# The start of a cross-attention kernel: one branch nested, first K copies ahead of the mask pieces, first maximum split by another engine

## The chip, the cores and the metric

The kernel runs on one NeuronCore of a Trainium2 chip. The metric is the device time of one execution in microseconds (us). Engines are named as in the profile: PE is TensorE (PEld its weight loads), DVE is VectorE, ACT is ScalarE, POOL is GpSimd, SP is SyncE, which here only starts transfers. SPq, ACTq and POOLq rows are transfers being issued by those engines.

## What is computed

Grouped-query cross-attention over 8 batches: 256 queries, 1601 keys, 32 query heads in 8 groups of 4, head size 8, then the output product, the residual and a layer norm.

```python
q = hidden_state @ Wq + bq
k = encoder_hidden_state @ Wk + bk
v = encoder_hidden_state @ Wv + bv
...
scores = jnp.einsum('bkgld,bksd->bkgls', q, k) * scale
scores = scores + encoder_attention_mask[:, :, None, :, :]
attn = jax.nn.softmax(scores, axis=-1)
out = jnp.einsum('bkgls,bksd->bkgld', attn, v)
...
x = out + hidden_state
...
return (x - mu) * jax.lax.rsqrt(var + EPS) * gamma + beta
```

The mask that is passed in holds only zeros. The kernel finds that out at run time.

## The kernel before

**Tiling.** Work goes by pairs of key-value heads, 4 pairs in a batch, 32 in all. For each pair there are two passes over the scores. The first finds each row's maximum: 32 *chunks*, each two matmuls of PE (L580, of 48 rows by 128 into a bank `PM`) and one `tensor_reduce` of DVE (L951 or L966) over them. There are two `PM` banks, so the matmuls of chunk n+2 wait until DVE has reduced chunk n. The 16 maxima per row are put together (`neg_max`, L957), written as three bf16 terms (`split_max`, four small operations into `max_part`), turned by PE (`turn_max`, L607), copied by DVE to `max_rows` (L991), and sent by two transfers of POOL (`load_max`, L1071) into three rows of `q_op`. With these rows in place the second pass makes scores less their maximum (L654), ACT takes their exponent (L893), and PE multiplies by V (L662).

**Q and K as bf16 terms.** Each of Q and K is projected in float32 (L552, L563), moved out by ACT with its bias (`take_q`, `take_kv`), and split by DVE into three bf16 parts (`split`, L307: cast, subtract, cast, subtract; K in two halves of the keys, h 0 and h 1). Transfers then copy the parts into the row groups of `q_op` and `k_op`. For the first pair these are `load_first_q` and `load_first_k`. Each of them copies for one head u of the pair, and waits for the parts through `q_split` and `k_split`. The first chunk waits for all copies of Q and for both heads' copies of K's half 0.

**The start.** Weights and biases come over ACT's queue; `xT`, the context and half of the mask of batch 0 over SP's; the other mask half over POOL's. POOL scales Q's bias into `bqs_sb`, then zeroes `v_all` and `v_op`, then issues the Q copies of head 1. All of this is in program order on POOL.

**The mask flags.** ACT sums the absolute mask of batch 0 (`scan_half`), and then 14 *pieces* for the other batches (`scan_piece`, 800 KB each, a ring of five buffers). PE adds the sums over partitions (`sum_over_partitions`, L638), ACT leaves a flag in `flag` (`take_flag`), and PE loads it and branches. `first_part` holds the first pair's 32 chunks and `LEAD_FIRST` = 6 *lead chunks* of the second pair; `second_part` holds lead chunks 6 and 7 and everything after. Each exists twice, with and without the mask. The first flag chooses a `first_part`, and both join behind it; then the second flag chooses a `second_part`. `LEAD_FLAG` is the lead chunk ahead of which PE sums the second flag, `FIRST_TURN` the one ahead of which it turns the first maximum. In `first_part` a spare matmul into `PO` (`keep_clock`, L744) follows each chunk.

**Order.** After the start, the order of all work is a string of letters per slot (`ORDER`), the same before and after.

Of the kernel before, what the change touches and what calls it, by code (L numbers as in the profile page):

```python
# [38 lines left out]
PAIRS = KVH // 2  # L39
# [19 lines left out]
FIRST_TURN = 3  # L59
# [3 lines left out]
LEAD_FLAG, LEAD_FIRST = 3, 6  # L63
# [119 lines left out]
def build(nc, xT, xN, ctxT, maskN, maskT, wq, bq, wkv, bkv, wo, bo, gamma, beta, out):  # L183
    ctx = ExitStack()
    with ctx:
# [68 lines left out]
        q_weights_loaded = sem("q_weights_loaded")  # L254
        kv_weights_loaded = sem("kv_weights_loaded")
        out_weights_loaded = sem("out_weights_loaded")
# [8 lines left out]
        first_q_pool_loaded = sem("first_q_pool_loaded")  # L265
        first_k_loaded = [sem(f"first_k_loaded{h}") for h in range(2)]
# [92 lines left out]

        early = probs[:].rearrange("p r j l -> p (r j l)")  # L360
# [18 lines left out]
        def load_first_k(eng, h, which):  # L379

            a, e = ((0, 2 * MB), (2 * MB, S))[h]
            for row, _, n in reversed(TERM_GROUPS):
                eng.wait_ge(k_split, 4 * h + PART_STEP[n - 1])
                for u in which:
                    eng.dma_start(k_op[0][TILE * u + row:TILE * u + row + n * HD, a:e],
                                  k_part[64 + u * HD:64 + (u + 1) * HD, 0:n, a:e]).then_inc(first_k_loaded[h], 16)
# [3 lines left out]
        def _(sp):  # L390
# [64 lines left out]
            load_first_k(sp, 0, (0, 1))  # L455
            load_first_k(sp, 1, (0,))
            load_piece(sp, 4)
# [24 lines left out]
            sp.wait_ge(first_q_pool_loaded, 6 * 16)  # L482
            for h in range(2):
                sp.wait_ge(first_k_loaded[h], 6 * 16)
# [48 lines left out]
        def _(pe):  # L533
# [78 lines left out]
            def first_chunk(k, with_mask):  # L612
# [3 lines left out]
                if k in (0, MCH // 2):  # L616
                    pe.wait_ge(first_k_loaded[c // 2], 6 * 16)
                if k == 0:
                    pe.wait_ge(first_q_loaded, 6 * 16)
                    pe.wait_ge(first_q_pool_loaded, 6 * 16)  # L620
                if with_mask and k == 0:
# [194 lines left out]
        def _(act):  # L816
# [93 lines left out]
            for dst, src in ((wq_sb, wq), (bq_sb, bq)):  # L910
                act.dma_start(dst[:], src).then_inc(q_weights_loaded, 16)
            for dst, src in ((wkv_sb, wkv), (bkv_sb, bkv)):
                act.dma_start(dst[:], src).then_inc(kv_weights_loaded, 16)
            act.wait_ge(kv_weights_loaded, 32)
            act.wait_ge(consts_ready, 3)
            for n, (kind, k) in enumerate(PROJECTION):
                if kind == "Q":
                    take_q(0, k, PX[n % 3], n)
                    if k == 1:
                        scan_half(1)  # L920
                elif kind == "KV":
                    take_kv(k, PX[n % 3], n)
                    if k == 3:
                        scan_half(0)
                        load_piece(act, 2)
                        load_piece(act, 3)
                    elif k > 0:
                        load_piece(act, k - 1)
                elif kind == "FLAG":
                    take_flag(LT, 0, PX[n % 3], n)  # L930
                else:
                    take_v(0, k, PX[n % 3], n)
            load_first_k(act, 1, (1,))
# [12 lines left out]
        def _(dve):  # L946
# [77 lines left out]
            reduce_pair(0, MCH - 1)  # L1024
            for k in range(FIRST_LEAD):
# [17 lines left out]
        def _(pool):  # L1043
            def load_mask_half(b):
                pool.dma_start(mask_sb[:, 1, :], maskN[b, P:2 * P, :]).then_inc(mask_loaded[1], 16)

            def split_max(pair, p):

                pool.wait_ge(max_done, pair + 1)
# [163 lines left out]
```

## Time and profile before

| | us |
|---|---|
| median of three runs | 1132.78 (1130.06 to 1134.5) |
| the profiled execution's own time | 1133.63 |
| span in its trace | 1131.7 |
| PE, DVE, ACT, POOL busy | 1086.9, 991.4, 971.5, 261.2 |
| mean granted TensorE clock | 0.966 |

The span is from the first to the last instruction of the trace. The busy times are sums over the whole span, in which the start of some 70 us weighs little. PE is busy for 96% of the span, but in the page's row of 40 slices the granted clock stands at half in the second and third, from 28 to 85 us.

### The profile page before, as it was taken

To read this page: it belongs to the slowest core of one execution; us is meant where nothing else is said; L and a number is where in the kernel's file an instruction comes from. 1 tells how busy PE (TensorE), PEld (TensorE's weight loads), DVE (VectorE), ACT (ScalarE), POOL (GpSimd) and SP (SyncE) were. 2 spreads that over 40 slices of the span, in tenths; PEclk is the share of its full clock that TensorE was granted. 3 is DMA by queue.
4 is the path that set the end of the run, shared out by engine and by line. 5 is a ranking of instruction groups with operands and counts; after the bars stand their busy time and mean duration, and the time that the engine had idled before them with its cause. 6 is when DMAs were issued, how large, how long until landed. Compare 5 with 4: busy or idle time off the path is not lost.

```text
span 1131.7 us, 27312 instructions
## 1 busy us (share of the span) xinstructions
PE 1086.9 (96%) x10956; PEld 369.7 (33%) x10956; DVE 991.4 (88%) x1177; ACT 971.5 (86%) x1852; POOL 261.2 (23%) x446
## 2 busy tenths in 40 slices
PE   4979999999999999999999999999999999998995
PEld 2113333333333333333333333333333333332332
DVE  5979999999999999989999999999999899999901
ACT  4648899888998899978998889988998889988993
POOL 4000510144003410135101531045101351012000
PEclk8559999999999999999999999999999999999997
DMA  8850142202421023111522024210331112220000
GB/s 280 315 163 12 20 139 68 45 15 50 125 50 44 19 68 113 50 43 19 154 53 45 17 50 124 51 42 21 86 115 38 34 23 84 52 46 20 2 2 11
DMA packets 50067, 76.54 MB, mean 68 GB/s; under 512 B 8729, under 2 KB 42641, under 8 KB 49937
## 3 DMA queue, kind: packets, MB, share of 16 engines
q1 hardware_dynamic: 45320, 63.91, 21.1%
q0 software_dynamic: 3392, 7.08, 1.8%
q10 hardware_dynamic: 1224, 3.75, 1.0%
q8 instruction: 90, 1.47, 0.5%
q14 instruction: 41, 0.33, 0.1%
HBM read 56.07 MB, written 2.10 MB: 51 GB/s over the span
## 4 chain that ended last, share of the span: by engine, by line
PE 86%; DVE 8%; issue 3%; DMA 1%; ACT 1%; ACTq 0%; POOL 0%; POOLq 0%; DVEq 0%; SPq 0%
PE PO L662 38%; PE PX L654 20%; PE PM L580 19%; PE PX L563 4%; DVE peaks L966 4%; DVE peaks L951 3%; PE PX L704 2%; PE PX L552 1%; PE PX L683 1%; ACT probs L893 1%; DMA bkv_sb<-in_bkv 1%; DMA k_op<-k_part 1%; PE PX L574 1%; PE PM L607 0%; PE PX L694 0%
## 5 line engine op out<-in xcount | busy, mean ns | idle before, releaser
L966 DVE TENSOR_REDUCE peaks<-PM 128x2 f32<-128x802 f32 x992 | 924.3, 986 | 61.8 <-PE PM L580 54.1
L893 ACT ACTIVATE probs<-PX 128x512 f32<-128x512 f32 (+1 forms) x1664 | 886.5, 595 | 63.6 <-PE PX L654 57.3
L662 PE MATMUL PO<-probs,v_op 128*32 128x256 f32 x6656 | 517.7, 391 | 0.2
L580 PE MATMUL PM<-k_op,q_op 48*128 48x401 bf16 (+1 forms) x2048 | 364.7, 346 | 21.6 <-DVE peaks L966 9.8
L654 PE MATMUL PX<-q_op,k_op 51*128 51x512 bf16 (+1 forms) x1664 | 348.6, 386 | 0.3
L662 PEld LDWEIGHTS PO<-probs,v_op 128*32 128x32 f32 x6656 | 139.0, 108 | 223.1 <-issue 155.7
L580 PEld LDWEIGHTS PM<-k_op,q_op 48*128 48x128 bf16 x2048 | 101.2, 94 | 266.4 <-DVE peaks L966 112.6
L654 PEld LDWEIGHTS PX<-q_op,k_op 51*128 51x128 bf16 (+1 forms) x1664 | 115.1, 95 | 185.3 <-ACT probs L893 165.4
L1083 POOL TENSOR_TENSOR att<-oq_sb,recip 128x128 f32<-128x128 f32 x32 | 12.9, 402 | 425.4 <-DVE recip L997 425.4
L1053 POOL CAST max_part<-neg_max 128x16 bf16<-128x16 f32 x32 | 6.4, 199 | 266.8 <-DVE neg_max L957 266.8
L563 PE MATMUL PX<-ctxT_sb,wkv_sb 128*128 128x400 f32 (+1 forms) x128 | 52.5, 538 | 1.5 <-DMA bkv_sb<-in_bkv 1.5
L1071 POOL DMA_DIRECT2D q_op<-max_rows x64 | 38.5, 603 | 66.7 <-DVE max_rows L991 66.6
L997 DVE RECIPROCAL recip<-oq_sb 128x16 f32<-128x16 f32 x32 | 7.8, 244 | 36.7 <-ACT oq_sb L869 36.7
L828 ACT ACTIVATE vk_f<-PX,bkv_sb 128x400 f32<-128x400 f32 (+1 forms) x32 | 19.0, 595 | 20.2 <-PE PX L563 20.2
L951 DVE TENSOR_REDUCE peaks<-PM 128x2 f32<-128x800 f32 (+1 forms) x32 | 28.9, 984 | 6.0 <-PE PM L580 6.0
L852 ACT ACTIVATE pieces<-pieces 128x1601 f32<-128x1601 f32 x14 | 21.5, 1534 | 10.9 <-DMA pieces<-in_maskN 8.6
L563 PEld LDWEIGHTS PX<-ctxT_sb,wkv_sb 128*128 128x128 f32 x128 | 22.8, 196 | 19.5 <-ACT probs L893 4.8
L552 PE MATMUL PX<-xT_sb,wq_sb 128*64 128x256 f32 x128 | 18.9, 423 | 5.7 <-DMA bq_sb<-in_bq 5.7
L311 POOL TENSOR_TENSOR vk_f<-vk_f,k_part 64x800 f32<-64x800 f32 (+1 forms) x14 | 23.9, 1706 | 1.1
L316 POOL TENSOR_TENSOR k_part<-vk_f,k_part 64x800 bf16<-64x800 f32 (+1 forms) x14 | 22.4, 1602 | 1.1
L744 PE MATMUL PO<-q_op 48*128 48x512 bf16 x32 | 20.1, 629 | 0.0
L1076 POOL COPY v_op<-v_all 128x208 f32<-128x208 f32 x33 | 11.9, 365 | 31.9 <-issue 25.7
(77 smaller groups left out, 347.2 us busy)
## 6 DMA issues: line engine op xcount, KB each, us to landing
ctxT_sb<-in_ctxT SPq DMA_DIRECT2D x24, 400.0 KB, 6.2
pieces<-in_maskN SPq DMA_DIRECT2D x10, 800.5 KB, 8.0
maskT_sb<-in_maskT SPq DMA_DIRECT2D x8, 896.0 KB, 6.7
mask_sb<-in_maskN POOLq DMA_DIRECT2D x8, 800.5 KB, 6.7
mask_sb<-in_maskN SPq DMA_DIRECT2D x8, 800.5 KB, 4.5
maskT_sb<-in_maskT SPq DMA_DIRECT2D x8, 640.0 KB
k_op<-k_part SPq DMA_DIRECT2D x62, 75.0 KB
ctxT_sb<-in_ctxT SPq DMA_DIRECT2D x8, 401.0 KB, 8.4
```

The source lines that it names most:

```text
L311: ops.tensor_tensor(src, src, part[:, 0, :], ALU.subtract).then_inc(step, 1)
L316: ops.tensor_tensor(part[:, 2, :], src, part[:, 1, :], ALU.subtract).then_inc(step, 1)
L552: last = nc.tensor.matmul(bank[half * KVH * HD:(half + 1) * KVH * HD, 0:L], lhsT=wq_sb[:, kt, 2 * half + k, :], rhs=xT_sb[:, kt, :], start ...
L563: last = nc.tensor.matmul(bank[:, 0:n], lhsT=wkv_sb[:, kt, :], rhs=ctxT_sb[:, kt, c * MB:c * MB + n], start=kt == 0, stop=kt == KT - 1)
L580: return nc.tensor.matmul(out, lhsT=q_op[p][TILE * u:TILE * u + PAD, col:col + P], rhs=k_op[p][TILE * u:TILE * u + PAD, s0:s0 + w], start= ...
L654: nc.tensor.matmul(bank[0:n, :], lhsT=k_op[p][TILE * u:TILE * u + ROWS, st * P:st * P + n], rhs=q_op[p][TILE * u:TILE * u + ROWS, half * H ...
L662: last = nc.tensor.matmul(PO[32 * j:32 * j + VW, 0:L], lhsT=v_op[p][0:n, st, j % 2, w:w + VW], rhs=probs[0:n, ring, j, a:a + L], start=st ...
L704: last = nc.tensor.matmul(bank[:, lt * D:(lt + 1) * D], lhsT=attT[:, lt, kt, :], rhs=wo_sb[:, kt, :], start=kt == 0, stop=kt == KT - 1)
L893: nc.scalar.activation(probs[0:n, (ST * p + st) % PRING, half * 2 + u, :], PX[use % 3][0:n, :], ACT.Exp).then_inc(px_taken, 1)
L951: nc.vector.tensor_reduce(peaks[:, 0, :, g, lt, c], PM[k % 2][:, :, 0:MB + c // 2], axis=AX.X, op=ALU.max)\
L966: nc.vector.tensor_reduce(peaks[:, pair % 2, :, g, lt, c], PM[mod][:, :, 0:MB + 1], axis=AX.X, op=ALU.max)\
L1071: pool.dma_start(q_op[p][TILE * u + PAD:TILE * u + ROWS, :], max_rows[u * n:(u + 1) * n, :])\
```

## The change

The branch on the second flag stands inside the unmasked side of the first, right behind `first_part(False)`; the masked side goes on into a `second_part(True)` of its own, which PE's program now holds twice. `LEAD_FLAG` goes from 3 to 5, `FIRST_TURN` from 3 to 1. The weights and biases have semaphores of their own, and both biases are loaded behind both weights. The first four mask pieces were issued by ACT between its projections' moves; all are issued by SP now, the first two behind its K copies of half 0. The K copies of half 0 were all SP's; head 0 stays with SP, head 1 goes to POOL, behind POOL's Q copies. The first `split_max` is DVE's, right behind `neg_max`. ACT's scan of mask half 1 moves from behind Q's second move to behind K's second. SP loads the next batch's inputs only when the first maxima are in place.

```diff
-FIRST_TURN = 3
+FIRST_TURN = 1
...
-LEAD_FLAG, LEAD_FIRST = 3, 6
+LEAD_FLAG, LEAD_FIRST = 5, 6
...
             load_first_q(sp, 0, first_q_loaded)
-            load_first_k(sp, 0, (0, 1))
-            load_first_k(sp, 1, (0,))
-            load_piece(sp, 4)
+            load_first_k(sp, 0, (0,), first_k_loaded[0])
+            load_piece(sp, 0)
+            load_piece(sp, 1)
+            load_first_k(sp, 1, (0,), first_k_loaded[1])
+            for i in range(2, 5):
+                load_piece(sp, i)
...
             load_slot(0, 2)
+            sp.wait_ge(max_loaded[0], 32)
             load_x(1)
-            sp.wait_ge(max_loaded[0], 32)
+            sp.wait_ge(pads_ready[3], 1)
+            load_slot(0, 3)
             load_maskT(0, 0)
             load_maskT(0, 1)
-            sp.wait_ge(pads_ready[3], 1)
-            load_slot(0, 3)
...
-            pe.wait_ge(q_weights_loaded, 32)
+            pe.wait_ge(q_weights_loaded, 16)
...
-                    pe.wait_ge(kv_weights_loaded, 32)
+                    pe.wait_ge(kv_weights_loaded, 16)
...
             with pe.If(first_mask == 0):
                 first_part(False)
+                pe.wait_ge(px_taken, len(PROJECTION) + 1)
+                go(pe)
+                any_mask = pe.value_load(flag[0:1, 1:2].bitcast(I32))
+                with pe.If(any_mask == 0):
+                    second_part(False)
+                with pe.Else():
+                    second_part(True)
             with pe.Else():
                 first_part(True)
-
-            pe.wait_ge(px_taken, len(PROJECTION) + 1)
-            go(pe)
-            any_mask = pe.value_load(flag[0:1, 1:2].bitcast(I32))
-            with pe.If(any_mask == 0):
-                second_part(False)
-            with pe.Else():
                 second_part(True)
...
-            for dst, src in ((wq_sb, wq), (bq_sb, bq)):
-                act.dma_start(dst[:], src).then_inc(q_weights_loaded, 16)
-            for dst, src in ((wkv_sb, wkv), (bkv_sb, bkv)):
-                act.dma_start(dst[:], src).then_inc(kv_weights_loaded, 16)
-            act.wait_ge(kv_weights_loaded, 32)
-            act.wait_ge(consts_ready, 3)
+            act.dma_start(wq_sb[:], wq).then_inc(q_weights_loaded, 16)
+            act.dma_start(wkv_sb[:], wkv).then_inc(kv_weights_loaded, 16)
+            act.dma_start(bq_sb[:], bq).then_inc(q_bias_loaded, 16)
+            act.dma_start(bkv_sb[:], bkv).then_inc(kv_bias_loaded, 16)
+            act.wait_ge(consts_ready, 2)
...
-                    if k == 3:
+                    elif k == 3:
                         scan_half(0)
-                        load_piece(act, 2)
-                        load_piece(act, 3)
-                    elif k > 0:
-                        load_piece(act, k - 1)
...
             reduce_pair(0, MCH - 1)
+            split_max(dve, nc.vector, 0, 0)
...
-            pool.wait_ge(q_weights_loaded, 32)
+            pool.wait_ge(q_bias_loaded, 16)
...
             load_first_q(pool, 1, first_q_pool_loaded)
+            load_first_k(pool, 0, (1,), first_k_pool_loaded)
             pool.wait_ge(px_taken, len(PROJECTION))
             for p in range(PAIRS):
                 place_v(p, p)
-            split_max(0, 0)
             load_max(0, 0)
```

PE before, at the end of `first_part(False)`: the flag's sum, the turned maximum, lead chunks 3, 4 and 5 (two rows each), and a branch. The names in square brackets are semaphores.

```order
L638 MATMUL PX<-abs_sum,ones 1x16 [waits ones_ready,abs_done,px_taken]
L607 MATMUL PM<-ident_b,max_part 48x128 [waits pm_taken,max_split]
L580 MATMUL PM<-k_op,q_op 128x401 [waits pm_taken]
L580 MATMUL PM<-k_op,q_op 128x401
L580 MATMUL PM<-k_op,q_op 128x401 [waits pm_taken]
L580 MATMUL PM<-k_op,q_op 128x401
L580 MATMUL PM<-k_op,q_op 128x401 [waits pm_taken]
L580 MATMUL PM<-k_op,q_op 128x401
L801 UNCONDITIONAL_BRANCH
```

The first two rows move in the change: the turned maximum to lead chunk 1, the flag's sum to lead chunk 5.

PE before, behind the masked `first_part`, which that branch jumps over: its end, the flag's load and branch, lead chunks 6 and 7, and the first score product.

```order
L803 UNCONDITIONAL_BRANCH
L808 TENSOR_LOAD flag [waits px_taken]
L809 COMPARE_AND_BRANCH
L580 MATMUL PM<-k_op,q_op 128x401 [waits pm_taken]
L580 MATMUL PM<-k_op,q_op 128x401
L580 MATMUL PM<-k_op,q_op 128x401 [waits pm_taken]
L580 MATMUL PM<-k_op,q_op 128x401
L654 MATMUL PX<-q_op,k_op 128x512 [waits max_loaded0,px_taken]
```

These rows, from the load on, follow lead chunk 5 directly in the change.

PE of the change at the same end of `first_part(False)`: the flag's sum, lead chunk 5, the flag's load and branch, lead chunks 6 and 7, and the first score product.

```order
L665 MATMUL PX<-abs_sum,ones 1x16 [waits ones_ready,abs_done,px_taken]
L606 MATMUL PM<-k_op,q_op 128x401 [waits pm_taken]
L606 MATMUL PM<-k_op,q_op 128x401
L832 TENSOR_LOAD flag [waits px_taken]
L833 COMPARE_AND_BRANCH
L606 MATMUL PM<-k_op,q_op 128x401 [waits pm_taken]
L606 MATMUL PM<-k_op,q_op 128x401
L606 MATMUL PM<-k_op,q_op 128x401 [waits pm_taken]
L606 MATMUL PM<-k_op,q_op 128x401
L681 MATMUL PX<-q_op,k_op 128x512 [waits max_loaded0,px_taken]
```

The unconditional branch between lead chunk 5 and the flag's load is gone from this path, and the flag's sum stands two lead chunks nearer to its use.

POOL before, from the last of its Q copies to its first transfers of the maxima: four copies that place V, the split of the first maximum, and two transfers. `px_taken` and `max_done` are what the copies and the split wait for.

```order
L376 DMA q_op<-q_part 8x512 [waits q_split]
L376 DMA q_op<-q_part 8x512
L1076 COPY v_op<-v_all 128x26x8 [waits px_taken]
L1076 COPY v_op<-v_all 128x26x8 x3
L1053 CAST max_part<-neg_max 128x2x8 [waits max_done]
L1055 TENSOR_TENSOR max_rest<-neg_max,max_part 128x16 [waits max_split]
L1058 CAST max_part<-max_rest 128x2x8 [waits max_split]
L1060 TENSOR_TENSOR max_part<-max_rest,max_part 128x2x8 [waits max_split]
L1071 DMA q_op<-max_rows 3x8x128 [waits max_split,max_turned]
L1071 DMA q_op<-max_rows 3x8x128
```

The split leaves POOL in the change, and K copies come in.

POOL of the change, the same stretch:

```order
L398 DMA q_op<-q_part 8x512 [waits q_split]
L398 DMA q_op<-q_part 8x512
L407 DMA k_op<-k_part 8x800 [waits k_split]
L407 DMA k_op<-k_part 16x1x800 [waits k_split]
L407 DMA k_op<-k_part 24x1x800 [waits k_split]
L1084 COPY v_op<-v_all 128x26x8 [waits px_taken]
L1084 COPY v_op<-v_all 128x26x8 x3
L1079 DMA q_op<-max_rows 3x8x128 [waits max_turned]
L1079 DMA q_op<-max_rows 3x8x128
```

Three K copies have come in behind the six Q copies, and the four operations of the split have left.

## Rows read from the trace of the kernel before

**Rows 1.** The page's first line.

```profile
span 1131.7 us, 27312 instructions
```

**Rows 2.** The chain that ended last, its first 80 us: start, length, what.

```profile
2.24 8.61 DMA bkv_sb<-in_bkv
...
10.89 4.75 PE PX L563 x8
...
20.91 7.60 DMA k_op<-k_part
...
29.11 28.87 DVE peaks L951 x32
...
64.24 2.76 issue
```

**Rows 3.** Transfers, first 70 us: queue, count, size each, median us to landing.

```profile
wkv_sb<-in_wkv ACTq DMA_DIRECT2D x1, 128.0 KB, 7.8
...
bq_sb<-in_bq ACTq DMA_DIRECT2D x1, 1.0 KB, 4.5
bkv_sb<-in_bkv ACTq DMA_DIRECT2D x1, 0.5 KB, 8.6
```

**Rows 4.** POOL's timeline: start, length, operation, count, idle before it and releaser.

```profile
5.75 0.26 POOL L1157 TENSOR_SCALAR bqs_sb<-bq_sb 128x2 f32<-128x2 f32 x1 [2.29 <-DMA bq_sb<-in_bq]
...
13.02 3.43 POOL L376 DMA_DIRECT2D q_op<-q_part  x6 [1.58 <-DVE q_f L311]
...
59.27 0.22 POOL L1060 TENSOR_TENSOR max_part<-max_rest,max_part 128x16 bf16<-128x16 f32 x1
61.82 1.26 POOL L1071 DMA_DIRECT2D q_op<-max_rows  x2 [2.33 <-DVE max_rows L991]
```

**Rows 5.** POOL's last two Q copies: durations (ns), starts, landings.

```profile
L376 POOL DMA_DIRECT2D q_op<-q_part x2: 567/576/585, 15.3 to 15.9; - x2
DMA to landing us min/median/max: 1.7/3.1/4.5
```

**Rows 6.** Issues of mask pieces and first K copies, from the timeline.

```profile
15.67 0.34 ACTq L368 DMA_DIRECT2D pieces<-in_maskN  x1
...
16.96 6.90 SPq L385 DMA_DIRECT2D k_op<-k_part  x9
...
39.32 4.06 SPq L368 DMA_DIRECT2D pieces<-in_maskN  x5
```

**Rows 7.** PE's branches at L801 and the flag's load (min/median/max ns).

```profile
L801 PEldq COMPARE_BRANCH  x2: 98/1968/3838, 21.7 to 62.5; - x2
...
L808 PEldq TENSOR_LOAD <-flag x1: 321/321/321, 66.5 to 66.5; - x1
```

**Rows 8.** PE's timeline around the second flag.

```profile
60.00 0.21 PE L638 MATMUL PX<-abs_sum,ones 128*1 128x16 f32 x2
...
62.48 0.52 PE L580 MATMUL PM<-k_op,q_op 48*128 48x401 bf16 x2 [0.61 <-DVE peaks L966]
67.00 0.85 PE L580 MATMUL PM<-k_op,q_op 48*128 48x401 bf16 x4 [4.00 <-issue]
```

**Rows 9.** DVE's timeline: K's second split, and around the first maximum.

```profile
19.84 0.58 DVE L309 CAST k_part<-vk_f 64x801 bf16<-64x801 f32 x1 [0.17 <-DVE k_part L316]
...
58.00 0.22 DVE L957 TENSOR_REDUCE neg_max<-peaks 128x16 f32<-128x64 f32 x1
58.50 2.79 DVE L966 TENSOR_REDUCE peaks<-PM 128x2 f32<-128x802 f32 x3 [0.28 <-DVE neg_max L957]
...
67.55 8.42 DVE L966 TENSOR_REDUCE peaks<-PM 128x2 f32<-128x802 f32 x9 [3.33 <-PE PM L580]
```

**Rows 10.** ACT's timeline: the end of the last piece's scan.

```profile
55.69 0.18 ACT L852 ACTIVATION_READ_ACCUMULATOR pieces<-pieces 128x1 f32 x1
```

**Rows 11.** Two stretches: busy us (instructions) of PE, PEld, DVE, ACT, POOL; clock.

```profile
67.00:82.40 15.40, 14.91 (x78) 3.08 (x80) 12.31 (x13) 9.46 (x18) 0.00 (x0) 0.50 0.51 134
82.40:97.80 15.40, 14.81 (x168) 4.43 (x164) 14.24 (x17) 12.25 (x23) 0.83 (x4) 0.99 0.18 51
```

More of the change, by code:

```diff
@@ L254, in build @@
         q_weights_loaded = sem("q_weights_loaded")
+        q_bias_loaded = sem("q_bias_loaded")
         kv_weights_loaded = sem("kv_weights_loaded")
+        kv_bias_loaded = sem("kv_bias_loaded")
         out_weights_loaded = sem("out_weights_loaded")
@@ L357, in normalize, with split_max @@
                 ops.tensor_tensor(y_out[:, t, :], z_sb[:, t, :], beta_sb[:], ALU.add).then_inc(ln_step, 1)
+        def split_max(eng, ops, pair, p):
+            eng.wait_ge(max_done, pair + 1)
+            src = neg_max[:, p % 2, :].rearrange("p (u a) -> p u a", u=2)
+            rest = max_rest[:].rearrange("p (u a) -> p u a", u=2)
+            go(eng)
+            ops.tensor_copy(max_part[:, :, 0, :], src).then_inc(max_split, 1)
+            eng.wait_ge(max_split, 4 * pair + 1)
+            ops.tensor_tensor(rest, src, max_part[:, :, 0, :], ALU.subtract).then_inc(max_split, 1)
+            eng.wait_ge(max_split, 4 * pair + 2)
+            go(eng)
+            ops.tensor_copy(max_part[:, :, 1, :], rest).then_inc(max_split, 1)
+            eng.wait_ge(max_split, 4 * pair + 3)
+            ops.tensor_tensor(max_part[:, :, 2, :], rest, max_part[:, :, 1, :], ALU.subtract)\
+                .then_inc(max_split, 1)
+            eng.wait_ge(max_split, 4 * pair + 4)
+            go(eng)
         early = probs[:].rearrange("p r j l -> p (r j l)")
@@ L377, in load_first_q, with load_first_k @@
                                   q_part[a:a + HD, qpart:qpart + 1, :].to_broadcast([HD, n, HALF])).then_inc(loaded, 16)
-        def load_first_k(eng, h, which):
+        def load_first_k(eng, h, which, loaded):
             a, e = ((0, 2 * MB), (2 * MB, S))[h]
@@ L385, in load_first_k @@
                     eng.dma_start(k_op[0][TILE * u + row:TILE * u + row + n * HD, a:e],
-                                  k_part[64 + u * HD:64 + (u + 1) * HD, 0:n, a:e]).then_inc(first_k_loaded[h], 16)
+                                  k_part[64 + u * HD:64 + (u + 1) * HD, 0:n, a:e]).then_inc(loaded, 16)
         @block.sync
@@ L482, in _ @@
             sp.wait_ge(first_q_pool_loaded, 6 * 16)
+            sp.wait_ge(first_k_pool_loaded, 3 * 16)
             for h in range(2):
[L484 removed]
+                sp.wait_ge(first_k_loaded[h], (3 + 3 * h) * 16)
             sp.sem_inc(slot_loaded[0], LOADS)
@@ L931, in _ @@
                 else:
+                    if k == 0:
+                        act.wait_ge(consts_ready, 3)
                     take_v(0, k, PX[n % 3], n)
-            load_first_k(act, 1, (1,))
+            load_first_k(act, 1, (1,), first_k_loaded[1])
             for i in range(PIECES):
@@ L1045, in load_mask_half @@
                 pool.dma_start(mask_sb[:, 1, :], maskN[b, P:2 * P, :]).then_inc(mask_loaded[1], 16)
-            def split_max(pair, p):
-                pool.wait_ge(max_done, pair + 1)
-                src = neg_max[:, p % 2, :].rearrange("p (u a) -> p u a", u=2)
-                rest = max_rest[:].rearrange("p (u a) -> p u a", u=2)
-                go(pool)
-                nc.gpsimd.tensor_copy(max_part[:, :, 0, :], src).then_inc(max_split, 1)
-                pool.wait_ge(max_split, 4 * pair + 1)
-                nc.gpsimd.tensor_tensor(rest, src, max_part[:, :, 0, :], ALU.subtract).then_inc(max_split, 1)
-                pool.wait_ge(max_split, 4 * pair + 2)
-                go(pool)
-                nc.gpsimd.tensor_copy(max_part[:, :, 1, :], rest).then_inc(max_split, 1)
-                pool.wait_ge(max_split, 4 * pair + 3)
-                nc.gpsimd.tensor_tensor(max_part[:, :, 2, :], rest, max_part[:, :, 1, :], ALU.subtract)\
-                    .then_inc(max_split, 1)
-                pool.wait_ge(max_split, 4 * pair + 4)
-                go(pool)
             def load_max(pair, p):
```

12 lines of the change are left out of this document (8 added, 4 removed).

## The prediction

> **What bounds the kernel now.** I read the chain of waits first. Over the whole span the chain lies mostly on TensorE, and there the change touches nothing: the slots' order is the same. All edits lie in the first 70 us, so the chain's first pieces decide [rows 2]. They are, in order: the last bias over ScalarE's queue (issued 2.24, landed 10.85), half of K's projection from 10.89, a copy of K's parts that takes 7.60 us to land (20.91 to 28.51), the first 32 reductions on VectorE without a gap (28.87 us), and then 2.76 us in which nothing runs on the chain, at 64.24. Three of these are waits that the change goes for: the bias, the K copy and the gap.
>
> For the K copy I read who else was on the rings. ScalarE began to issue mask pieces at 15.67, just before SyncE's nine K copies from 16.96 [rows 6]. GpSimd's last two Q copies show what a piece on the rings costs a small copy: the one ahead of it landed in 1.7 us, the one issued at 15.9, just behind the first piece, in 4.5 [rows 5].
>
> For the gap I read the branches by their lines. TensorE's jump from the end of the unmasked first part took 3.838 us, the other branch of that line, which falls through, 0.098 [rows 7]. It starts at 62.5, with lead chunk 5 [rows 8]. The flag's load follows at 66.5 in 0.32 us, and lead chunk 6 at 67.00, so a load and a branch that isn't taken cost 0.5. The scans that feed the flag had ended at 55.87 [rows 10], 4.1 us before its sum at 60.00 [rows 8]. So the gap is the jump, not the flag.
>
> **The change part by part.** I count from the landing of the first chunk's last K copy, L, which is 28.51 before.
>
> *The biases.* Each ScalarE issue takes its turn on the rings. The second place landed at 5.7 (GpSimd's use of Q's bias at 5.75 [rows 4], 4.5 us after its issue [rows 3]), the fourth at 10.85, and the third, `wkv`, 7.8 us after an issue that lies between (1.2 and 2.24, so about 1.7): 9.5. Q's bias now stands third. I take 9.5 for it; bounds 5.7 and 10.85. ScalarE can move Q at 9.8 where it waited until 10.85, so Q's and K's parts come about 1 us earlier. K's first half is split at 19.67 before (0.17 ahead of 19.84 [rows 9]), then at about 18.7.
>
> *What stands behind that bias on GpSimd.* From its use at 5.75 to the end of the memsets behind it, GpSimd needs 5.7 us (13.02 less 1.58 is 11.44 [rows 4]). With the bias at 9.5 it is free at 15.2. Six Q copies take 3.43 us [rows 4], to 18.7, and the three K copies that come in behind them 0.57 each [rows 5]: the last one starts at 19.8. VectorE's split is no longer what it waits for; the queue is.
>
> *The K copy's landing.* SyncE's own three copies stand ahead of the pieces and hardly meet them. GpSimd's last one, at 19.8, falls right behind the pieces that SyncE issues at about 19. The nearest row is the Q copy behind a piece: 4.5. So L is 24.3, a gain of 4.2. Bounds: with Q's bias on time and the rings empty, 18.7 and 1.7 give 20.4, a gain of 8.1; with the 7.6 of the old K copy, 27.4, a gain of 1.1.
>
> *From L to the second part.* Before, lead chunk 6 is reduced at 67.55 [rows 9], L + 39.0, and TensorE is through with chunks 6 and 7 at 67.85 [rows 8], L + 39.3, when the first score product can follow. After: `neg_max` ends at 58.22 [rows 9], L + 29.7, as before. The split's four operations are now on VectorE, no row shows them there, and 128x16 is small. GpSimd needed 1.27 for it (58.22 to 59.49, rows 9 and [rows 4]); nothing is the lower bound, as 0.28 stood idle there anyway [rows 9]. Four at the 0.22 of `neg_max` are 0.9, which I take: L + 30.6, 0.6 later than the 58.50 of before. Then lead chunk 0 (0.93, a third of 2.79 [rows 9]), the copy of the turned maximum (as `neg_max`, 0.22) and five chunks: L + 36.4. The flag is summed behind lead chunk 4's matmuls, at about L + 34.1, moved in 0.5, loaded and branched on in 0.5, all before L + 35.5, when lead chunk 4 frees the bank for chunk 6. So with the jump gone VectorE goes on without a gap: lead chunk 6 is reduced 2.6 earlier against L. Chunk 7's matmuls must now wait for chunk 5's reduction and end at L + 37.0: 2.3 earlier. The score products hang on these, so I take 2.3.
>
> *The maximum's transfers.* Before, GpSimd issued them from 61.82 [rows 4], L + 33.3. The turn now stands two chunks earlier, so they start near L + 32.1 and end near L + 33.3. They wait for nothing from the split on GpSimd, and the next batch's inputs now stay behind them. A landing of 3 us brings the rows at L + 36.3, still ahead of the score product at L + 37. Without that cover each us late would cost a us.
>
> *The pieces.* They start about 3.3 us later than 15.67, but SyncE reached the last five only at 39.32 [rows 6], and it now issues three K copies fewer (0.77 each, [rows 6]) and four pieces more (0.34 each, [rows 6]): about 0.9 earlier. The end of the scans moves by something between -0.9 and +3.3; I take +1, 56.9. The flag's sum comes at 24.3 + 34.1 = 58.4. So it is hidden, with 1.5 us of cover. If that cover goes, TensorE's queue stops at the sum, ahead of lead chunk 5, and VectorE behind it.
>
> *At nothing.* ScalarE's moved scan stands between moves that wait for TensorE; the masked copy of the second part is never run; SyncE's later slot 3 and mask transfers serve slots that begin tens of us later.
>
> **Sum.** 4.2 + 2.3 = 6.5 us. The profiled execution took 1133.63 (span 1131.7 [rows 1], 1.9 around it), 0.85 above the median of the runs shown. 1133.63 - 6.5 is 1127.1; against the median it is 1126.3. I say 1126.5. 0.5% of this kernel is 5.7 us, about what a measurement of it can tell from no change; the edge is at 1127.1.
>
> **The rivals.**
>
> 1. *Q's bias lands early* (it is 1 KB). Then L is 20.4, but the flag's sum would come at 54.5, ahead of the scans' 56.9, and 2.2 is given back: 8.1 + 2.3 - 2.2 = 8.2, so 1124.6. Against it: the third place landed late before.
>
> 2. *The flag becomes the bound.* If the pieces' end slides by 5 us, to 60.9, lead chunk 6 starts 1.2 later, 62.1 instead of 67.00: a gain of 4.9, 1127.9. For it: pieces are large and the rings were busy to the end.
>
> 4. *GpSimd's K copies come later than the old ones*: slower. GpSimd's first Q copy started at 13.02, released by VectorE's subtraction of Q's split, after 1.58 us idle [rows 4]. If each of the three K copies waits 1.58 for VectorE's split of half 1, the last starts at 24.5; with 7.6 to land, L is 32.1, 3.6 later than before, less 2.3: 1.3 slower, 1134.1. It decides from L = 30.8 on. The Trainium skill, SBUF — State Buffer, section "SBUF: two separate sides", has the rule for it: GpSimd can't write a transfer's descriptors while VectorE holds the shared port in one of its faster copy modes, and such a transfer then looks blocked by VectorE. The one wait above agrees with it in direction, behind a subtraction rather than a copy.
>
> 5. *The clock rises earlier.* In the 15.4 us from 67.00 the granted clock was 0.5 and VectorE made 13 reductions; in the next 15.4 at 0.99 it made 17 [rows 11]. Four chunks are 3.7 us. If TensorE's shorter pauses keep the clock at 2.4 GHz, or bring it back at once, that comes on top: 10.2, 1122.6. Against it: the spare matmuls of the first part didn't raise it before.
>
> **How the numbers follow.** Forecast 0.48, rival 1 0.17, 2 0.13, 3 0.08, 4 0.06, 5 0.08. The forecast's own range, from its bounds for the landing and the split, is 1123.5 to 1129.5, and some six tenths of it lie below 1127.1. That gives faster 0.30, and 0.15, 0.04 and 0.08 from rivals 1, 2 and 5: about 0.57. Slower by over 0.5% is part of rival 4, 0.04. The rest, 0.39, is within 0.5%. The range of 1121.5 to 1131.0 takes in rivals 1, 2, 3 and 5 and leaves out the far ends.
>
> **What would show it.** Right: no jump row between the first and second part, a load and a branch of 0.5 us together; VectorE without a gap from the first chunk to lead chunk 7 but for the split; the first chunk released by a K copy from GpSimd at 23 to 25, with GpSimd free at about 15; the scans' end before the flag's sum; the clock's rise moved by about as much as the second part's start. Wrong: a first chunk after 27; TensorE waiting at the flag's sum; a pause of 3 us behind the nested branch; score products that wait for the maximum's transfers.

## The result, and the profile after

The change makes the kernel faster by 4.8 us: 1127.97 us (median of 7 executions, 1126.74 to 1129.03) against 1132.78 (7 executions of the kernel before, 1130.06 to 1135.0). The ratio is 0.9955, interval 0.9943 to 0.9967. The forecast was 1126.5. The profiled execution took 1129.03; its trace has the span on the page's first line, 4.5 less than in [rows 1].

```profile
span 1127.2 us, 27314 instructions
```

The chain of waits of the first 80 us answers to [rows 2] (start, length, what):

```profile
1.73 4.30 DMA bq_sb<-in_bq
...
10.28 4.40 DVE q_part L312
...
20.67 2.66 DMA k_op<-k_part
...
23.94 28.87 DVE peaks L977 x32
...
57.60 0.52 PE PM L606 x2
58.11 3.59 issue
61.70 0.21 PE PX L665 x2
```

The K copy now lands 2.66 us after its start, at L = 23.33, where it took 7.60 and landed at 28.51. The 28.87 us of reductions are the same. The old gap of 2.76 at 64.24 is gone, but two new pieces stand here: a cast of VectorE that takes 4.40 us, and 3.59 us ahead of L665, the sum for the second flag.

The cast first. GpSimd's timeline around it (start, length, operation, count, idle before and releaser):

```profile
9.05 0.26 POOL L1165 TENSOR_SCALAR bqs_sb<-bq_sb 128x2 f32<-128x2 f32 x1 [5.60 <-DMA bq_sb<-in_bq]
...
10.02 4.37 POOL L1169 MEMSET v_op<- 128x1248 f32 x4
14.45 0.43 POOL L1172 MEMSET v_op<- 128x26 f32 x4
15.45 3.75 POOL L398 DMA_DIRECT2D q_op<-q_part  x6 [0.57 <-POOL v_op L1172]
19.19 1.82 POOL L407 DMA_DIRECT2D k_op<-k_part  x3
```

And VectorE's, there and around the first maximum:

```profile
10.28 4.39 DVE L312 CAST q_part<-q_f 128x512 bf16<-128x512 f32 x1 [2.57 <-issue]
...
15.49 0.43 DVE L317 CAST q_part<-q_f 128x512 bf16<-128x512 f32 x1
...
52.83 0.22 DVE L983 TENSOR_REDUCE neg_max<-peaks 128x16 f32<-128x64 f32 x1
53.57 0.17 DVE L369 CAST max_part<-neg_max 128x16 bf16<-128x16 f32 x1 [0.52 <-DVE neg_max L983]
...
54.62 1.00 DVE L992 TENSOR_REDUCE peaks<-PM 128x2 f32<-128x802 f32 x1 [0.17 <-DVE max_part L376]
...
62.41 0.99 DVE L992 TENSOR_REDUCE peaks<-PM 128x2 f32<-128x802 f32 x1 [3.06 <-PE PM L606]
63.99 8.42 DVE L992 TENSOR_REDUCE peaks<-PM 128x2 f32<-128x802 f32 x9 [0.59 <-PE PM L606]
```

Two casts of the same shape and types took 4.39 and 0.43 us. The long one begins inside GpSimd's run of four memsets (10.02 to 14.39) and ends 0.3 after it. It is 4 us lost on the chain: Q's parts, and K's behind them, come late. Lead chunk 6 is reduced at 63.99, 3.56 earlier than in [rows 9].

TensorE around the second flag, to be read beside [rows 8]:

```profile
57.60 0.52 PE L606 MATMUL PM<-k_op,q_op 48*128 48x401 bf16 x2 [0.39 <-DVE peaks L992]
61.70 0.21 PE L665 MATMUL PX<-abs_sum,ones 128*1 128x16 f32 x2 [3.59 <-issue]
...
63.44 0.85 PE L606 MATMUL PM<-k_op,q_op 48*128 48x401 bf16 x4 [1.07 <-DVE peaks L992]
64.08 0.63 PE L681 MATMUL PX<-q_op,k_op 51*128 51x512 bf16 x1
```

The load of the flag and the branches of the line behind it (count, min/median/max ns, first and last start), to be read beside [rows 7]:

```profile
L832 PEldq TENSOR_LOAD <-flag x1: 892/892/892, 62.4 to 62.4; - x1
...
L833 PEldq COMPARE_BRANCH  x2: 63/1860/3657, 63.3 to 1113.5; - x2
```

The branch at 63.3 falls through in 0.063 us. The one of 3.657 is at 1113.5, behind the last matmuls, and the kernel before has its like there (3.739 at 1118.3). The jump between the two parts is gone. The chain calls the 3.59 "issue", as it names no releaser; ScalarE's timeline names it, with the end of the last piece's scan:

```profile
61.42 0.19 ACT L879 ACTIVATION_READ_ACCUMULATOR pieces<-pieces 128x1 f32 x1
```

The scans end at 61.61, where they ended at 55.87 [rows 10], and the sum follows 0.09 later. SyncE's queue shows why the pieces came late:

```profile
14.76 4.44 SPq L398 DMA_DIRECT2D q_op<-q_part  x6
19.24 2.14 SPq L407 DMA_DIRECT2D k_op<-k_part  x3
21.42 1.19 SPq L390 DMA_DIRECT2D pieces<-in_maskN  x2
...
43.09 6.23 SPq L390 DMA_DIRECT2D pieces<-in_maskN  x5
```

The Q copies wait for the long cast's first part, the K copies stand behind them, and the first piece is issued at 21.42 where it was issued at 15.67 [rows 6]: 5.75 later, and the scans end 5.74 later. That the two agree so closely is chance: over the experiments the end follows the first piece only roughly.

The same two stretches as [rows 11], now from the second part's new start:

```profile
63.44:78.84 15.40, 14.90 (x88) 3.19 (x88) 12.75 (x14) 10.06 (x20) 0.00 (x0) 0.57 0.51 154
78.84:94.24 15.40, 14.81 (x169) 4.65 (x169) 14.78 (x19) 12.36 (x24) 0.83 (x4) 1.00 0.53 159
```

The granted clock is 0.57 in the first, where it was 0.50, so TensorE comes back from 1.2 to 2.4 GHz a little sooner behind that start, and VectorE makes 14 reductions instead of 13. (In stretches of 2 us the granted clock leaves 0.50 between 76 and 78; in the kernel before between 82 and 84.) One reduction is 0.9 us. With the 3.56 of the start this comes to the 4.5 by which the span is shorter.

### The profile page after: what moved, and what is told of

Same layout as the page of the kernel before. It is cut to its first block, busy times and chain, and to the rows that moved or that the text cites. A ratio compares the mean times of both kernels' runs of the same rounds, so it can differ in the third digit from the quotient of the medians.

```text
span 1127.2 us, 27314 instructions
## 1 busy us (share of the span) xinstructions
PE 1083.8 (96%) x10956; PEld 369.0 (33%) x10956; DVE 996.2 (88%) x1181; ACT 971.6 (86%) x1852; POOL 264.1 (23%) x445
## 4 chain that ended last, share of the span: by engine, by line
PE 85%; DVE 9%; issue 3%; ACT 1%; DMA 1%; POOL 0%; ACTq 0%; POOLq 0%; DVEq 0%
PE PO L689 37%; PE PX L681 19%; PE PM L606 19%; DVE peaks L992 5%; PE PX L589 4%; DVE peaks L977 3%; PE PX L731 2%; PE PX L578 1%; PE PX L710 1%; ACT probs L920 1%; PE PX L600 1%; PE PM L633 0%; PE PX L721 0%; DVE q_part L312 0%; DMA bq_sb<-in_bq 0%
## 5 line engine op out<-in xcount | busy, mean ns | idle before, releaser
L879 ACT ACTIVATE pieces<-pieces 128x1601 f32<-128x1601 f32 x14 | 21.5, 1538 | 20.3 <-DMA pieces<-in_maskN 20.3
```

## The experiments

All ratios are to the kernel before, run on the same chip, over five rounds. Experiments 1, 2, 4 and 5 ran on one chip, 3, 6, 7 and 8 on a second and 9 to 11 on a third; the kernel before took 1132.49, 1132.83 and 1132.61 us there, so medians of different chips compare to about 0.3 us.

**1. GpSimd's memsets ahead of its wait for Q's bias** (`memset_first`). The changed kernel, with the memsets put ahead of one wait. ScalarE now waits for the third of GpSimd's constants, as the scaled bias has become the third:

```diff
-            act.wait_ge(consts_ready, 2)
+            act.wait_ge(consts_ready, 3)
...
-            pool.wait_ge(q_bias_loaded, 16)
-            nc.gpsimd.tensor_scalar(bqs_sb[:], bq_sb[:], SCALE, ...
 ... minus_half, v_all and v_op are zeroed here
+            pool.wait_ge(q_bias_loaded, 16)
+            nc.gpsimd.tensor_scalar(bqs_sb[:], bq_sb[:], SCALE, ...
```

> The changed kernel with GpSimd's memsets of v_all and v_op ahead of its wait for Q's bias. Theory (VectorE's first cast of Q took 4.39 us instead of 0.43 because it stood behind GpSimd's v_op memsets of 10.02 to 14.39): the cast takes 0.43 again, the first chunk starts near 19 instead of 23.4, the first pieces are issued 4.4 earlier, the scans end near 57.2 instead of 61.6, and the time is about 4.3 below the changed kernel's 1128.0: 1123.6. Rival (the cast was long for another reason, such as its input or a transfer): the cast stays at 4.4 and the time at 1128. Second rival (the scans' end hangs on the rings and not on when the first piece is issued): the first chunk at 19, but the second part still near 63.4 and the time near 1128.

Measured: 1123.91 us, ratio 0.992 [0.9906, 0.9935], below the interval of the change itself. GpSimd:

```profile
4.15 4.36 POOL L1167 MEMSET v_op<- 128x1248 f32 x4
...
10.04 0.26 POOL L1173 TENSOR_SCALAR bqs_sb<-bq_sb 128x2 f32<-128x2 f32 x1 [1.18 <-DMA bq_sb<-in_bq]
```

VectorE:

```profile
11.27 0.43 DVE L312 CAST q_part<-q_f 128x512 bf16<-128x512 f32 x1 [3.57 <-issue]
```

TensorE at the sum:

```profile
57.34 0.21 PE L665 MATMUL PX<-abs_sum,ones 128*1 128x16 f32 x2 [2.32 <-issue]
```

The same four memsets (4.36 us) now run before the cast, and the cast takes 0.43. The bias was even a little later (10.04). So the long cast was the memsets' doing, and it cost about 4 us. The sum is still held, by 2.32: the flag is the bound here too.

**2. Ten pieces instead of fourteen** (`ten_pieces`). The masks of the last two batches are not loaded ahead or scanned here, so the flag speaks for the others alone.

```diff
-PIECES = LT * (B - 1)
+PIECES = 10
```

> The changed kernel with the second flag taken from 10 of the 14 mask pieces (the masks of the last two batches are neither loaded ahead nor scanned). Theory (TensorE stood at the flag's sum from 58.1 to 61.7 because the scans ended at 61.6): the scans end near 53.3, the sum isn't held, lead chunk 6 is reduced near 61.2 instead of 64.0, and the time is 2.8 lower: 1125.2. Rival (what holds the second part is the landing of the maximum's transfers, or the branch, and not the scans): no wait at the sum, but lead chunk 6 or the first score product still near 63.5 to 64, time 1127.5 to 1128.

Measured: 1125.49 us, ratio 0.9933 [0.9921, 0.9945]. VectorE:

```profile
10.29 4.39 DVE L312 CAST q_part<-q_f 128x512 bf16<-128x512 f32 x1 [2.60 <-issue]
...
55.62 12.90 DVE L992 TENSOR_REDUCE peaks<-PM 128x2 f32<-128x802 f32 x14
```

TensorE at the sum:

```profile
57.99 0.20 PE L665 MATMUL PX<-abs_sum,ones 128*1 128x12 f32 x2
```

With the scans out of the way, nothing holds the sum, and VectorE reduces 14 lead chunks without a gap. That is the stretch from L to the second part as forecast. The cast is as long as in the change. What the held flag costs is thus about 2.5 us in medians.

**3. Both** (`memset_ten`): the edits of 1 and 2 together, the same masks left out.

> GpSimd's memsets first, and the second flag from 10 of 14 pieces (the masks of the last two batches are not scanned). Theory (with the cast free, the scans' end, 57.2, still holds the flag's sum, and nothing else stands behind it): no wait at the sum, VectorE without a gap from the first chunk on, lead chunk 6 reduced near 57.2 instead of 59.8, time near 1121.4 against the 1123.9 of memset_first. Rival (the maximum's transfers, issued at 53 and landing 3 to 4 us later, or the flag's own load, come next): a gap of over 1 us stays and the time is 1123 or more.

Measured: 1120.06 us, ratio 0.9883 [0.9868, 0.9899]. VectorE:

```profile
51.41 12.90 DVE L992 TENSOR_REDUCE peaks<-PM 128x2 f32<-128x802 f32 x14
```

Neither loss hides the other: taken away together they give 7.9 us in medians, 4.1 and 2.5 each alone. The 1.4 us between 7.9 and their sum is within the intervals, which are some 3 us wide.

**4. The nested branch alone** (`branch_only`): the kernel before, and of the change only this.

```diff
                 first_part(False)
+                pe.wait_ge(px_taken, len(PROJECTION) + 1)
+                go(pe)
+                any_mask = pe.value_load(flag[0:1, 1:2].bitcast(I32))
+                with pe.If(any_mask == 0):
+                    second_part(False)
+                with pe.Else():
+                    second_part(True)
             with pe.Else():
                 first_part(True)
-
-            pe.wait_ge(px_taken, len(PROJECTION) + 1)
...
+                second_part(True)
```

> The kernel before with the nested branch alone. Theory (the jump of 3.84 us costs 3.3 on VectorE, but the score products next wait for the maximum's transfers, which had landed by 66.2): VectorE's gap at 64.2 closes, the first score product comes at about 66.2 instead of 67.6, gain 1.5 to 2: 1131. Rival (nothing stands behind the jump): gain 3.3, 1129.4. Second rival (the cost of fetching code comes back at the nested branch): 1132.8.

Measured: 1130.28 us, ratio 0.9978 [0.9969, 0.9987]. The branches of the nested line:

```profile
L806 PEldq COMPARE_BRANCH  x2: 63/1696/3330, 61.5 to 1114.2; - x2
```

TensorE at the first score product:

```profile
66.00 0.58 PE L654 MATMUL PX<-q_op,k_op 51*128 51x512 bf16 x1 [2.63 <-DMA q_op<-max_rows]
```

The same product in the kernel before:

```profile
67.64 0.63 PE L654 MATMUL PX<-q_op,k_op 51*128 51x512 bf16 x1
```

The landing of the last K copy, and VectorE's lead chunks 3 to 7, here:

```profile
20.02 7.06 DMA k_op<-k_part
...
60.02 4.57 DVE L966 TENSOR_REDUCE peaks<-PM 128x2 f32<-128x802 f32 x5
```

The jump is gone, but TensorE stops 2.63 us for the maximum's rows. In medians the branch alone gives 2.2 us. The trace has to be read from the landing L, which is 27.08 here, 1.43 earlier than before, and that is not the branch's doing. Counted from L the first score product comes only 0.2 earlier (L + 38.9 for L + 39.1); but lead chunks 6 and 7 are already reduced, and the products behind it follow sooner. That the rest of the jump's cost needs the first maximum to be turned and sent earlier, as in the change, is argued: no run has the branch and the earlier turn alone.

**5. The change with the old join** (`joined`): the part of the diff in 4 undone, all else as changed.

```diff
-                pe.wait_ge(px_taken, len(PROJECTION) + 1)
-                go(pe)
...
-                second_part(True)
+            pe.wait_ge(px_taken, len(PROJECTION) + 1)
+            go(pe)
...
```

> The changed kernel with the old order of branches: both sides of the first join, and the second flag's branch follows. Theory: the jump over the masked first part costs 3.8 us again, from about 62 on, since TensorE reaches it only after the flag's sum let it go: lead chunk 6 near 66.5 instead of 63.4, time about 3 higher than the changed kernel: 1131. Rival (the fetch behind the jump is hidden by the wait for the flag): 1128.

Measured: 1130.85 us, ratio 0.9981 [0.9972, 0.999]. The branches behind the first part:

```profile
L828 PEldq COMPARE_BRANCH  x2: 98/1930/3762, 18.0 to 60.9; - x2
```

TensorE:

```profile
65.31 0.85 PE L606 MATMUL PM<-k_op,q_op 48*128 48x401 bf16 x4 [3.79 <-issue]
```

The jump's 3.762 us are back, behind a flag that is held as well. Without the nesting 2.9 of the change's 4.8 us are lost.

**6. Q's bias loaded second** (`bias_second`): the change, with `bq` ahead of `wkv` on ScalarE's queue.

```diff
-            act.dma_start(wkv_sb[:], wkv).then_inc(kv_weights_loaded, 16)
             act.dma_start(bq_sb[:], bq).then_inc(q_bias_loaded, 16)
+            act.dma_start(wkv_sb[:], wkv).then_inc(kv_weights_loaded, 16)
```

> The changed kernel with Q's bias loaded second again, ahead of K's weights. Theory (the lock between VectorE's cast and GpSimd's memsets hangs on when the bias lands, as the memsets stand behind it): GpSimd uses the bias near 6, its memsets end near 11.7, the cast ends by 12.2 instead of 14.7, K's projection starts near 9.5, the first chunk near 21 instead of 23.4; time 2 to 2.5 below the changed kernel: 1125.7. Rival (K's weights, now third, come so late that K's parts are no earlier): first chunk near 23, time 1128.

Measured: 1126.16 us, ratio 0.9941 [0.9927, 0.9955]; the interval overlaps that of the change. VectorE:

```profile
9.07 2.23 DVE L312 CAST q_part<-q_f 128x512 bf16<-128x512 f32 x1 [1.37 <-issue]
```

GpSimd:

```profile
6.67 4.37 POOL L1169 MEMSET v_op<- 128x1248 f32 x4
```

The cast begins at 9.07 and ends at 11.30; the memsets end at 11.04. It is again as long as what was left of the memsets, 1.97 us, and 0.26 more. The sum is held here too, by 2.41.

**7. Piece 0 right behind the masks** (`memset_early`): experiment 1, and

```diff
+            load_piece(sp, 0)
...
-            load_piece(sp, 0)
```

with the first line behind the loads of batch 0's mask.

> GpSimd's memsets first, and the first of the mask pieces issued by SyncE right behind the mask, ahead of the K copies (from about 4 us). Theory: one piece then lies on the rings until about 16.5 and delays the first K copies by under 1 us, while the scans end about 2 us earlier, so the flag is no longer held and the time falls by 1 to 2: 1122.5. Rival (a piece ahead of the copies costs what it cost before, 2.8 to 5 us on the landing): the first chunk near 24, time 1126 or more.

Measured: 1123.04 us, ratio 0.9915 [0.9901, 0.993], not told apart from experiment 1. The sum waits 1.46 us instead of 2.32, at 56.25. A piece that is issued 14.6 us earlier moves the scans' end by 1.1 us only.

**8. The flag later** (`memset_late`): experiment 1, and the flag's sum and both leads later.

```diff
-LEAD_FLAG, LEAD_FIRST = 5, 6
+LEAD_FLAG, LEAD_FIRST = 7, 8
```

> GpSimd's memsets first, and the flag's sum and branch two lead chunks later (7 and 8 in place of 5 and 6); all pieces are scanned. Theory: VectorE reduces two chunks more while TensorE waits for the scans; the sum is held for under 1 us instead of 2.3, but the first score product still waits for the flag, near 59.3 instead of 59.85: time 0.5 to 1.5 below memset_first's 1123.9. Rival (the second part's start alone decides): no change, 1123.9.

Measured: 1123.15 us, ratio 0.9913 [0.99, 0.9927], not told apart from experiment 1. TensorE:

```profile
56.59 0.21 PE L665 MATMUL PX<-abs_sum,ones 128*1 128x16 f32 x2 [0.73 <-issue]
...
58.37 0.58 PE L681 MATMUL PX<-q_op,k_op 51*128 51x512 bf16 x1 [1.12 <-DMA q_op<-max_rows]
```

The sum waits 0.73 where it waited 2.32, but now the score product waits 1.12 for the maximum's transfers, the next thing late.

**9. Four pieces ahead of the K copies again** (`memset_ahead`): experiment 1, with pieces 0 to 3 issued by ScalarE where the kernel before issued them.

```diff
+                        load_piece(act, 0)
...
+                        load_piece(act, 1)
...
+                        load_piece(act, 2)
+                        load_piece(act, 3)
...
-            load_piece(sp, 0)
-            load_piece(sp, 1)
...
-            for i in range(2, 5):
-                load_piece(sp, i)
+            load_piece(sp, 4)
```

> GpSimd's memsets first, and the first four mask pieces issued by ScalarE during K's projection again, ahead of the first K copies, as in the kernel before. Theory (a piece on the rings holds a small copy back): the first K copy lands some 3 to 5 us later than in memset_first (20.3), near 24, while the scans end 3 to 5 us earlier and no longer hold the flag's sum, so the second part starts near 61 instead of 59.2 and the time is 1 to 2 above memset_first: 1125.5. Rival (the copies' landing hangs on their number on SyncE's queue alone, now halved): the first chunk near 20.5, the flag free, time near 1121.

Measured: 1126.48 us, ratio 0.9943 [0.9928, 0.9957]. That is 2.6 us above experiment 1 in medians, with intervals that just overlap. The chain:

```profile
16.93 7.10 DMA k_op<-k_part
```

VectorE:

```profile
24.63 28.86 DVE L979 TENSOR_REDUCE peaks<-PM 128x2 f32<-128x800 f32 x32 [4.76 <-PE PM L603]
...
56.35 12.91 DVE L994 TENSOR_REDUCE peaks<-PM 128x2 f32<-128x802 f32 x14
```

The pieces ahead free the flag (no gap in 14 lead chunks) and take the landing from the 2.56 us of experiment 1 to 7.10, near the 7.60 of [rows 2]. The K copies are shared by SyncE and GpSimd here as in the change, so their number on one queue is not what made them slow. Pieces early and K late, or the other way: the one is exchanged for the other.

**10. Two late pieces ahead of the second pair's K copies** (`memset_order`): experiment 7, and

```diff
+            load_piece(sp, 9)
+            load_piece(sp, 10)
...
-            for i in range(9, PIECES):
+            for i in range(11, PIECES):
```

> The kernel memset_early with pieces 9 and 10 issued by SyncE ahead of the second pair's six K copies instead of behind them. Theory (the scans' end hangs on the 4 us gap between the ninth and the tenth scan, which comes of SyncE reaching the last five pieces only at 38.7): the gap shrinks by 1 to 2 us, the scans end near 54.5, the flag's sum is hardly held, the time falls by about 1 more, to 1122. Rival (the rings are full, and the K copies displace the pieces wherever they stand): 1123.

Measured: 1123.66 us, ratio 0.9917 [0.9903, 0.993]. The sum is still held by 1.40, at 56.35. It gave nothing: the place of these two pieces on SyncE's queue is not what sets the scans' end.

**11. The first split back on GpSimd** (`ten_poolsplit`): experiment 3 (the same masks left out), with

```diff
-            split_max(dve, nc.vector, 0, 0)
...
+            split_max(pool, nc.gpsimd, 0, 0)
```

> The kernel memset_ten (10 of 14 pieces, memsets first) with the first maximum split by GpSimd again, the turn still at lead chunk 1. Theory (the split on VectorE costs 1.5 us of its gapless stream, and the turned maximum isn't waited for): the pause between the last first chunk's maximum and lead chunk 0 falls from 1.56 to 0.3, lead chunk 6 comes 1.0 to 1.3 us earlier, time 1119.0 against 1120.1. Rival (the turn on TensorE waits for GpSimd's slower split, and VectorE behind it): no gain, 1120.

Measured: 1121.15 us, ratio 0.9901 [0.9886, 0.9916], not told apart from experiment 3. VectorE:

```profile
49.49 0.99 DVE L992 TENSOR_REDUCE peaks<-PM 128x2 f32<-128x802 f32 x1 [0.28 <-DVE neg_max L983]
51.34 0.22 DVE L1017 COPY max_rows<-PM 48x128 bf16<-48x128 bf16 x1 [0.85 <-PE PM L606]
```

Lead chunk 0 starts 0.28 after `neg_max`, but the next thing waits 0.85 for the turned maximum. As far as these runs tell, it does not matter which engine splits the first maximum while the turn stands at lead chunk 1.

Experiments 1, 7, 8 and 10 leave nothing of the computation out and beat both kernels, by 8.6 to 9.8 us against the kernel before; among them the runs don't decide.

## Why the prediction came near, and where it failed

The time lay 1.5 us above the forecast and inside its range. The gain of 0.45% is clear of no change by its interval, but it is under the half per cent that I asked of "faster", to which I had given the larger chance. Two steps failed, and that the time came so near is in part luck. In the traces 4.5 us were gained for a forecast of 6.5. The landing gave 5.2 for 4.2, in part by another way than mine. From L to the first score product 1.6 were lost where I had a gain of 2.3: the product starts at L + 40.75, and before at L + 39.13 (67.64; I had read 67.85). The clock gave about 0.9 back.

*The jump.* Right on the jump itself. It was 3.838 us [rows 7], it is gone, and the nested branch takes 0.063. Experiments 4 and 5 show it from both sides, and with them rival 3 falls: nothing like it came back at the nested branch. A load of the flag costs more than in [rows 7], 0.89 for 0.32, and from the sum's start to lead chunk 6 there are 1.74 us where I had 1.0 to 1.2.
```profile
q8 instruction: 3, 0.05, 0.3%
```

and one in the change:

```profile
q8 instruction: 1, 0.02, 0.1%
```

In the kernel before one of them, 16 KB, runs for about 1.0 us from 63.9, inside the jump (62.5 to 66.3); in experiment 5 one runs for 1.4 us from 61.9, inside the jump there (60.9 to 64.7). In the change and in experiment 4, which have no jump there, none of this queue runs between 45 and 70. So code is fetched while each of these jumps lasts. What the other 2.4 to 2.8 us of them are made of, no row shows.

*The biases.* Failed. The bias was used at 9.05, for which I had 9.5, and GpSimd was free at 14.88 (15.2). But "Q's and K's parts come about 1 us earlier" was wrong: K's half 0 was split at 20.12, 0.45 later than before. With the bias late, GpSimd's memsets come late, just over VectorE's first cast. I had followed the late bias along GpSimd's own queue alone, and not asked what else the memsets would stand beside. Experiments 1 and 6 show it: the cast lasts until just behind the memsets, wherever it starts among them. Without them my 1 us was too small: in experiment 1 K's half 0 is split at 17.15, 2.5 earlier than before. The Trainium skill, SBUF — State Buffer, section "SBUF: two separate sides", states the lock from both sides: of a VectorE operation in a two-port mode and a GpSimd operation, the first to start keeps the shared port and the other is fully blocked. I used the rule in one direction only, for rival 4, VectorE ahead of GpSimd's transfers. It struck in the other. The trace agrees (4.39 beside the memsets, 0.43 without them), and the cast did not get in between the four memsets either: it ended 0.28 behind the last.

*The K copy's landing.* The size was near, 5.2 us for 4.2, and the way was not. The parts were late by 1.4 against my 18.7. But no piece stood ahead of the K copies: SyncE's Q copies waited for the same long cast, so the pieces behind them moved too, to 21.42, past GpSimd's last K copy (issue from 20.42). The landing took 2.66 and not 4.5. The last to land was SyncE's third K copy, which the chain starts at 20.67; GpSimd's last, issued from 20.42, took 2.5 and so landed at 22.9. Experiment 1 shows the worth without the long cast: landing at 20.26, a gain of 8.2, which I had as the bound (8.1). Experiment 9 shows that the pieces ahead are the cause of the old 7.6. Rival 4 was wrong: GpSimd's three K copies ran in 1.82 us without a wait. Its price was too high as well: of the 1.58 idle in [rows 4], 0.8 is the wait for the cast whose result the copy carries, which ends at 12.24.

*The pieces.* Failed, and this decided. I put the scans' end at 56.9, "so it is hidden, with 1.5 us of cover". It came at 61.61, and the flag held TensorE by 3.59 us: rival 2, with a slide of 5.74 where that took 5. That its time, 1127.9, is the measured one is luck: it had lead chunk 6 start at 62.1, and it started at 63.44. Two things were wrong. I let SyncE's place for the last five pieces set the end and had it 0.9 earlier; it came at 43.09, 3.8 later than before. And I had the first pieces 3.3 later, where they were issued 5.75 later. The end goes with the first few pieces as a group, though only roughly: the four of experiment 9, from 11.74 on, bring it to 54.03; from 18.45 (experiment 1) it is 57.24, from 21.42 (the change) 61.61. It is no fixed distance, as from 21.80 (experiment 5) it is 60.76; the one early piece of experiment 7 brings it to 56.16 only, and moving two of the last five (experiment 10) does nothing. What sets the pace in between was not put to a test. In the trace of the change the 16 DMA engines are busy for 99% of the stretch from 24 to 52, ScalarE waits 20.3 us in all for pieces to land, and SyncE 5.9 us for a free buffer, which points to the transfers more than to the ring of five buffers. And my cover hung on a landing at 24.3. In experiment 1 the scans end at 57.24, close to my 56.9, and the flag is held all the same, by 2.32, since everything else came earlier. Rival 1 had reckoned with this (a landing of 20.4, the flag late by 2.2, 1124.6), though by an early bias, and the bias was not early.

*From L to the second part.* The split was mis-sized: VectorE stood 1.57 us between `neg_max` and lead chunk 0, for which I took 0.9. The four operations are 0.17 or 0.18 each, less than my 0.22, but 0.52 lie ahead of the first and 0.17 behind the last. By experiment 11 the split on GpSimd would have gained nothing. The gapless stretch is right where the flag is free (experiments 2, 3 and 9): in experiment 2 lead chunk 6 is reduced at about L + 36.9, against my L + 36.4. In the change it is L + 40.7.

*The maximum's transfers.* Right for the change: they start at 56.04, L + 32.7, and nothing waits for them. Experiments 4 and 8 show what the price is when the cover goes: 2.63 and 1.12 us.

*The clock.* Rival 5 in small: 0.57 for 0.50 in the first 15.4 us, one reduction more, 0.9 us. The rise came some 6 us earlier, not by about as much as the second part's start, 3.6. Why it rises sooner behind the second part's start in the one trace than in the other stays open.

## What to carry to other kernels

When a wait on one engine moves, ask what moves behind it and which operations of other engines it now stands beside: here a bias one place later slid four memsets over a cast, and cost 4 us. A cover is worked out against the schedule after the change, not the one before: each us that the landing gained was taken from the cover of the flag. And a jump over code can cost as much as a transfer, so read its row before trusting that a branch is cheap.

## What the runs showed of the hardware

- A cast of 128x512 from f32 to bf16 on VectorE takes 0.43 us alone, 4.39 when it starts 0.26 after the first of four GpSimd memsets of 4.37 us in all, and 2.23 when 1.97 of them are left. It ends 0.26 to 0.28 behind the last of them. VectorE's own memsets (128x1601, bf16) were not held: in experiment 1 they took 1.39 us at 4.63 and 6.31, beside the same GpSimd memsets, as at 1.13, ahead of them.
- TensorE's jump over the masked side of the first part took 3.838 us in the kernel before and 3.762 in experiment 5, with one 16 KB packet of the instruction queue inside it; a branch that falls through took 0.063 to 0.098.
- With four 800 KB pieces issued shortly ahead of the first K copies (12.5 to 37.5 KB) or among them, the last of these copies took 7.1 to 7.6 us to land (before, experiments 4 and 9); with the pieces behind them it took 2.6 to 2.7 (the change, experiment 1).
- TensorE's load of the flag took 0.31 to 0.32 us in the kernel before and in experiments 2, 3, 4, 5, 9 and 11, and 0.83 to 1.14 in the change and in experiments 1, 6, 7, 8 and 10, where the sum had been held and the load followed with no jump between. Why it is longer there is open.
